# Reordering TensorE and ScalarE work ahead of the first FFN row in a fused scan and FFN kernel

**Profiler page.** The page is one execution under the profiler, slowest core; times in us unless marked ns, Lnnn a source line. Parts: engine busy times, 40 slices in busy tenths (PEclk is TensorE's granted clock), DMA queues, the critical chain, the costliest instruction groups (busy, mean ns, idle before and its releaser), DMA issues.

```text
span 792.9 us, 7932 instructions
## 1 busy us (share of the span) xinstructions
PE 638.0 (80%) x2340; PEld 248.0 (31%) x2340; DVE 647.5 (82%) x767; ACT 565.2 (71%) x818; POOL 557.8 (70%) x298
## 2 busy tenths in 40 slices
PE   6566747788959797999889898987887979777894
PEld 3121212524425232333333332322322323223442
DVE  2489778767878999889989999898989898957763
ACT  3577954757769969687869696959596867656671
POOL 2026468674778979778888887888879797865531
PEclk9766877899888889898969696959595959597997
DMA  4299860545932111132311111134112020000000
GB/s 102 66 269 303 309 184 17 169 133 152 304 110 74 40 54 40 54 86 78 70 47 44 42 52 41 44 93 103 44 42 52 27 54 27 14 13 1 27 14 27
DMA packets 38459, 67.82 MB, mean 86 GB/s; under 512 B 10848, under 2 KB 13408, under 8 KB 36240
## 3 DMA queue, kind: packets, MB, share of 16 engines
q1 hardware_dynamic: 38416, 67.31, 29.7%
HBM read 46.32 MB, written 4.46 MB: 64 GB/s over the span
## 4 chain that ended last, share of the span: by engine, by line
PE 43%; DVE 14%; POOL 14%; ACT 14%; issue 10%; DMA 3%; SPq 1%; ACTq 0%; DVEq 0%; POOLq 0%
PE ring L1484 12%; PE ring L1549 10%; PE y_ps L1462 7%; PE du_ps L1449 5%; DVE hb L1059 5%; POOL up_sb L580 4%; ACT dA L800 3%; POOL hb L602 3%; POOL h L587 3%; PE ring L1387 3%; DVE dbu_ps L1050 2%; POOL hb L580 2%; PE ring L1411 2%; PE ring L1522 2%; ACT up_sb L857 2%
## 5 line engine op out<-in xcount | busy, mean ns | idle before, releaser
L602 POOL TENSOR_TENSOR hb<-hb,bc_rep 128x2048 f32<-128x2048 f32 x63 | 285.1, 4527 | 96.2 <-DVE hb L1059 86.7
L1059 DVE TENSOR_TENSOR_SCAN hb<-dA,dbu_ps 128x1024 f32<-128x1024 f32 x128 | 292.4, 2284 | 10.6 <-ACT dA L800 1.7
L1050 DVE TENSOR_TENSOR dbu_ps<-du_ps,bc_rep 128x1024 f32<-128x1024 f32 x128 | 157.7, 1232 | 39.2 <-PE du_ps L1449 34.4
L800 ACT ACTIVATE dA<-dl_rep,a_neg 128x511 f32<-128x511 f32 x252 | 160.7, 710 | 14.4 <-DMA dl_rep<-delta 9.1
L1449 PE MATMUL du_ps<-du,sel_q 32*128 32x512 f32 x128 | 93.3, 816 | 51.6 <-DVE dbu_ps L1050 51.5
L1462 PE MATMUL y_ps<-hb,sel_s 128*32 128x512 f32 x512 | 123.0, 625 | 1.8 <-POOL hb L602 1.8
L1549 PE MATMUL ring<-w3T,hT 128*128 128x512 fp8e4 x256 | 94.8, 542 | 16.9 <-issue 16.9
L587 POOL TENSOR_TENSOR h<-h,up_sb 128x1024 f32<-128x1024 f32 x24 | 56.6, 2358 | 26.1 <-ACT up_sb L818 26.1
L580 POOL TENSOR_TENSOR up_sb<-h,g3b 128x1024 f32<-128x1024 f32 x24 | 56.3, 2368 | 0.4 <-DVE a L1137 0.4
L1549 PEld LDWEIGHTS ring<-w3T,hT 128*128 128x128 bf16 x256 | 30.5, 127 | 81.5 <-issue 66.4
L554 POOL TENSOR_TENSOR delta<-delta,relu 128x512 f32<-128x512 f32 x15 | 19.0, 1269 | 52.0 <-DVE delta L1029 49.1
(11 more groups left out here) (172 smaller groups left out, 1021.6 us busy)
## 6 DMA issues: line engine op xcount, KB each, us to landing
dl_rep<-delta SPq DMA_DIRECT2D x252, 64.0 KB, 2.0
bc_rep<-bc_scratch SPq DMA_DIRECT2D x32, 256.0 KB, 4.8
h<-in_L_ffn_w_dram SPq DMA_DIRECT2D x8, 1024.0 KB, 7.8
x<-in_L_ffn_w_dram SPq DMA_DIRECT2D x8, 1024.0 KB, 6.5
up_sb<-in_L_ffn_w_dram SPq DMA_DIRECT2D x8, 1024.0 KB, 6.6
xt<-in_x_dram SPq DMA_DIRECT2D x16, 256.0 KB, 3.5
out_dram<-x SPq DMA_DIRECT2D x16, 256.0 KB, 2.0
ctx_nat<-in_ctx_dram SPq DMA_DIRECT2D x4, 512.0 KB, 5.4
```

What stands on the lines that cost most here:

```text
L602: g.tensor_tensor(hb[:, s % 4, :, :], hb[:, s % 4, :, :], c_rep(s // 16), ALU.mult)\
L800: ins = a.activation(dA[:, s % 2, i, 1:L], dl[:, 1:L], ACT.Exp, scale=a_neg[:, s % 16, i:i + 1])
L1050: v.tensor_tensor(dbu_ps[:, :, :], du_ps[:, :].unsqueeze(1).to_broadcast([P, 2, L]), b_rep(b)[:, 2 * half:2 * half + 2, :], ALU.mult).then ...
L1059: v.tensor_tensor_scan(hb[:, s % 4, 2 * half:2 * half + 2, :].rearrange("p a l -> p (a l)"), dA[:, s % 2, 2 * half:2 * half + 2, :].rearra ...
```

**Starting point.**

| what | value |
|---|---|
| time, median of 3 runs (lowest to highest) | 792.21 us (789.86 to 793.18) |
| profiled execution: its own time, span | 794.68 us, 792.9 us |
| PE busy | 638.0 us (80%) |
| DVE busy | 647.5 us (82%) |
| ACT busy | 565.2 us (71%) |
| POOL busy | 557.8 us (70%) |
| mean granted TensorE clock | 0.823 of full speed |
| chain that ended last | PE 43%, DVE 14%, POOL 14%, ACT 14%, issue 10%, DMA 3% |

**Reference program.**

```
x_in  = in_proj_w @ ctx                      # 512 channels, positions along time
u     = silu(causal_conv4(x_in) + conv_b)
dt_lo, B, C = split(x_proj_w @ u)            # 16, 16, 16
delta = softplus(dt_proj_w @ dt_lo + dt_proj_b)
state = state * exp(delta * A) + (delta * u) * B      # scan over 512 positions
y     = (sum_n state * C + D * u) * silu(layernorm(x))
x1    = x + tanh(g_xattn) * y
gate, up = bitlinear(layernorm(x1), w1), bitlinear(..., w2)   # w1, w2: 2048 x 512
out   = x1 + tanh(g_ffn) * bitlinear(silu(gate) * up, w3)
# bitlinear: RMS norm, gain, rows rounded to 8 bits, weights round(tanh(w / mean|w|)) * artanh(mean|w|)
```

**Change tried.** With no FFN row under way (`f < 0`, tiles 0 to 3): TensorE does `sum_states` and the next `bcast_du` in step q = 3 ahead of the context and weight transposes, and ScalarE does `softplus` of the next tile ahead of the exponentials of the next step in q = 1. For tiles 1 to 4 the convolution comes last among TensorE's jobs of q = 1, behind the transpose of `yz`, `bcast_du` and the skip term; the ring order follows.

```diff
+LEARLY = 5
@@ ring_order
             if q == 1:
                 if k + 1 < KQ:
                     jobs.append(("dt", k + 1))
+                pair = [("yzT", k - 1)] if k >= 1 else []
                 if k >= 1 and k + AHEAD < KQ:
-                    jobs.append(("conv", k + AHEAD))
-                if k >= 1:
-                    jobs.append(("yzT", k - 1))
+                    pair.insert(len(pair) if k < LEARLY else 0, ("conv", k + AHEAD))
+                jobs += pair
@@ ScalarE
                         exps(s + 1, [1])
                         if et == ET - 1 and b + 1 < B:
                             xproj_evac(b + 1)
+                    elif q == 1 and f < 0:
+                        softplus(k + 1)
+                        exps(s + 1)
                     elif s + 1 < Q * KQ:
                         exps(s + 1)
@@
                     if q == 1:
-                        if k + 1 < KQ:
+                        if f >= 0 and k + 1 < KQ:
                             softplus(k + 1)
@@ TensorE
                     if q == 1:
                         if k + 1 < KQ:
                             dt_proj(k + 1)
-                        if k >= 1 and k + AHEAD < KQ:
+                        if LEARLY <= k < KQ - AHEAD:
                             convolve(k + AHEAD)
                         if k >= 1:
                             transpose_yz(k - 1)
                         bcast_du(s + 1)
                         skip_term(k)
+                        if 1 <= k < LEARLY:
+                            convolve(k + AHEAD)
@@
+                    if q == 3 and f < 0:
+                        sum_states(2 * k)
+                        bcast_du(s + 1)
                     if q == 3 and et == 2 and b + 2 < B:
                         ctx_transpose(b + 2)
                     transpose_w(s)
                     if q == 2 and f >= 0:
                         transpose_rows(f)
                     if q == 3:
-                        sum_states(2 * k)
                         if f >= 0:
+                            sum_states(2 * k)
                             gate_up(f, 0, s + 1 if s + 1 < Q * KQ else None)
-                        else:
-                            bcast_du(s + 1)
```

**Forecast.** Steps 4 to 17 were taken as bound by hand-overs between in-order engines, no engine full. Of some 15 us added up, about 4.5 to 5 us reach the first FFN row: 792.2 - 5 gives 787.2 us, range 781.5 to 791.5.

**Effect.** The kernel now needs 1.5% less time.

The changed kernel took 781.04 us (median of 4 runs, 779.68 to 783.10) against 792.69 us before (789.86 to 795.08): ratio 0.9848, 95% interval 0.9822 to 0.9875.

A forecast was written before the change was run, and what follows sets the result against it.

The forecast's parts named there:

- the two kinds of wait that go: VectorE's waits for du behind weight transposes (4.97 and 3.01 us), and for softplus behind 2.56 us of exponentials.
- The waits for du at steps 12 and 16 nearly vanish: Broadcasts of du in steps 11 and 15 stood behind weight transposes; VectorE's idle 4.97 and 3.01 us should nearly vanish.
- About 2.5 us from softplus in each of steps 5, 9 and 13: VectorE's softplus part no longer waits behind 2.56 us of ScalarE's exponentials, which still come in time for their scan.
- I count 4 us gained by the x projection, not 7: Transposes put off in step 11 delay the silu the next x projection needs, so 4 us are gained, not 7.
- The transposes of step 13 release the store, 4.4 us earlier: Step 13's transposes release the store to scratch (4.73 us), before the load of C; they come 4.4 us earlier.
- What step 15 saves is lost in the wait for C: GpSimd waits for the load of C (10.19 us), so step 15's saving does not reach the first FFN row.
- What follows should simply start earlier by what is saved: Whatever follows steps 4 to 17 starts earlier by the saving there; 4.5 to 5 us reach the first FFN row.
- The feared outcome: Transposes put off in steps 11 and 15 delay ScalarE's evacuations, silu and x projection: 796 us; slower by over 0.5%: 0.09.

**Why the prediction was wrong.**

It forecast 787.2 us (781.5 to 791.5) and 781.04 us was measured. The direction and the two kinds of wait that go were right. What was mis-sized is the gain that reaches the x projection of batch 1 and, through it, the first FFN row; a gain in later tiles was not foreseen. All gains below are counted from the scan of step 4, so that they leave out the 1.57 us by which the changed kernel's trace was ahead there; two executions of the unchanged kernel differ there by 1.65 us.

**The main cause of the measured outcome.** TensorE's early state sums and ScalarE's early softplus take waits out of one chain: it runs through the x projection of batch 1, the weight transposes of step 13, the store of B and C to scratch and the loads behind it, and ends ahead of the first FFN row. At the scan of step 18, behind those loads, the changed kernel stood 7.50 us ahead (7.87 us in a second trace). With the state sums put back behind the transposes, 0.90 us of that was left and the kernel took 791.09 us; with softplus put back behind the exponentials, 0.83 us and 789.33 us. Each alone on the kernel before gained 5.11 and 3.77 us there (786.84 and 788.96 us). The place of the convolution brought nothing that can be measured beside both: with it ahead again the kernel took 782.37 us. With only one of the two parts the late convolution is a loss of some 3 to 4 us at that scan (0.83 us left of 5.11, 0.90 of 3.77), and why is open. Beside the 7.50 us, the profiled executions differ by the 1.57 us ahead of step 4 and by 3.17 us between the scans of steps 28 and 60, where TensorE's clock differs; 0.68 us were lost between steps 18 and 28.

**The waits for du at steps 12 and 16 nearly vanish: right.** They went from 4.97 and 3.01 us to 1.23 and 0.17 us. The states were ready, as forecast. Behind the second, though, ScalarE's exponentials were late and the scan of step 16 waited 2.01 us for them, so that this scan gained only 1.0 us on that of step 14 (from 10.64 to 11.62 us). They had waited 6.33 us for delta, whose transfer stood behind the store and the load of B in the sync engine's list. ScalarE's row of them:

```profile
193.72 2.55 ACT L801 ACTIVATE dA<-dl_rep,a_neg 128x511 f32<-128x511 f32 x4 [6.33 <-DMA dl_rep<-delta]
```

**About 2.5 us from softplus in each of steps 5, 9 and 13: right in kind, too even in size.** The scan of step 6 gained 1.85 us. In step 9 the scans gained 1.28 us, as the state sum ahead of it took 6.54 us in place of 5.49 us. In step 13 the scan of step 14 gained 4.1 us on the second half of that of step 13. In both steps VectorE had waited 3.31 us for the transposed yz, which stood behind the convolution, and only then 0.59 us for ScalarE, so softplus could give 2.5 us there only together with the later convolution. With softplus first alone the 3.31 us stayed, and the scans gained 1.0 us in step 9.

**"I count 4 us gained by the x projection, not 7": this is the step that failed.** It started at 162.06 us in place of 170.50 us, 8.4 us earlier, of which 6.9 us are the change's and the rest the start's. That is the 3.1 us won by the scan of step 10 and the 3.7 us won between it and the scan of step 12. The prediction let the postponed transposes delay the silu that the projection needs. PE's and then ScalarE's timeline, before and after (L740 and L741 are the silu):

```profile
154.71 1.92 PE L1387 MATMUL ring<-ident,ctx_nat 128*128 128x128 f32 x8
156.41 1.39 PE L1387 MATMUL ring<-ident,h 128*128 128x128 f32 x8
158.62 1.15 PE L1387 MATMUL ring<-ident,h 128*128 128x128 f32 x8 [0.81 <-ACT ctxT L706]
...
169.47 1.09 PE L1449 MATMUL du_ps<-du,sel_q 32*128 32x512 f32 x2 [3.19 <-DVE dbu_ps L1050]
170.50 5.33 PE L1421 MATMUL ring<-u,w_xT 128*48 128x512 f32 x8
...
163.40 0.61 ACT L740 ACTIVATE u<-u 128x512 f32<-128x512 f32 x1
```

```profile
155.87 1.10 PE L1391 MATMUL ring<-ident,ctx_nat 128*128 128x128 f32 x8
156.80 1.91 PE L1391 MATMUL ring<-ident,h 128*128 128x128 f32 x16
158.55 1.88 PE L1415 MATMUL ring<-ctxT,w_inT 128*128 128x512 f32 x4
161.04 1.09 PE L1453 MATMUL du_ps<-du,sel_q 32*128 32x512 f32 x2 [0.61 <-DVE dbu_ps L1054]
162.06 3.63 PE L1425 MATMUL ring<-u,w_xT 128*48 128x512 f32 x8
...
161.99 0.61 ACT L741 ACTIVATE u<-u 128x512 f32<-128x512 f32 x1
```

Before, the projection followed a broadcast that waited for VectorE, until 169.47 us; ScalarE's silu had been done at 164.0 us (it started at 163.40 us and took 0.61 us), so it had 6.5 us of slack even ahead of the projection's first quarter, and only the last one reads it. And the postponed transposes ran from 155.87 to 158.71 us, 2.8 us, where they had taken from 154.71 to 159.77 us before. The silu was done at 162.6 us, which counted from the scan of step 4 is 0.2 us later than before: it did lose the 3.1 us won by step 10, as the prediction feared, but the slack took that up and the projection did not wait.

**The clock gave 1.7 us more at the same place; the prediction had no term for it.** The x projection itself took 3.63 us in place of 5.33 us. The next rows give both kernels' stretch of it, before and after (us, then busy time of PE, PEld, DVE, ACT and POOL with instruction counts, then the granted TensorE clock as a share of full speed, the DMA share and GB/s):

```profile
170.50:176.00 5.50, 5.50 (x11) 1.37 (x12) 5.26 (x3) 0.14 (x1) 3.60 (x1) 0.69 0.00 0
```

```profile
162.00:166.00 4.00, 4.00 (x11) 1.04 (x12) 3.90 (x4) 3.97 (x7) 1.67 (x1) 1.00 1.07 347
```

TensorE had idled 3.19 us before the broadcast ahead of it, and 0.61 us in the kernel after; the level fell from 2.4 to 1.2 GHz for a part of the first stretch and stayed at 2.4 GHz in the second. The Trainium skill, "TensorE: Matmul & The Clock Gate", Part 1, says that "the default state is throttled, and activity releases the throttle"; this pair of rows agrees. With the sums put back, TensorE idled 3.19 us there and the projection took 5.33 us again; with only the early sums it idled 0.61 us and the projection took 3.63 us.

**The transposes of step 13 release the store, 4.4 us earlier: too small, for the most part by the failed step.** The store started 10.8 us earlier, 9.2 us of it the change's: 6.9 us by the start of the x projection, 1.7 us by its clock and 0.6 us between it and the store, where among other things the weight transposes no longer waited 0.39 us for VectorE's softplus.

**"What step 15 saves is lost in the wait for C": right, and more than that was lost.** The scans stood 11.62 us ahead at step 16 and 7.50 us at step 18. GpSimd waited 11.90 us for C in place of 9.09 us, and the load took 2.2 us longer (12.39 us against 10.19). Its issue was 9.7 us earlier, and less these 2.2 us that is the 7.50 us. With the store and the load of B moved ahead of a weight load in the sync engine's list, and no compute engine's list touched, GpSimd's wait fell to 5.04 us, the scan of step 18 came 6.5 us earlier and the kernel took 777.58 us. So the late store took the 4 us back. It did so not by C alone: in a second execution of the changed kernel the load of C took 9.51 us and landed 2.5 us earlier, but GpSimd then waited 2.11 us for VectorE's softplus, and that scan came only 0.37 us earlier.

**"What follows should simply start earlier by what is saved": wrong by 3 us.** Between scans 28 and 60, where the two programs are the same, the changed kernel gained 3.17 us (3.15 us in its second trace); a second trace of the kernel before gained 0.17 us on the first over the same stretch. The granted clock goes with it. From the scan of step 36 to that of step 40, in the kernel before, in the changed kernel, and in the one with the early store, which lacks the gain (columns as above):

```profile
417.00:458.10 41.10, 37.17 (x133) 13.60 (x132) 37.85 (x44) 32.33 (x48) 34.39 (x17) 0.83 0.17 45
```

```profile
407.10:447.40 40.30, 35.96 (x133) 12.96 (x132) 37.86 (x45) 32.23 (x48) 35.15 (x17) 0.87 0.17 46
```

```profile
400.10:441.20 41.10, 37.15 (x134) 13.59 (x132) 37.83 (x45) 32.35 (x48) 34.34 (x17) 0.83 0.16 45
```

At 0.87 the four steps take 40.3 us, at 0.83 they take 41.1 us, and TensorE's busy time differs by 1.2 us. The changed kernel, the three with one part taken away and the one with softplus first alone had the gain; the kernel before, the one with the early sums alone and the one with the early store did not, or had 0.4 us of it. VectorE's and ScalarE's busy times are the same within 0.1 us, so the difference lies in TensorE's speed. What in the earlier steps decides the clock's course is not shown, and the head start at the scan of step 28 does not predict it: kernels with 0.16, 3.33 and 6.82 us of it had the gain, those with 5.98 and 13.68 us did not.

The feared outcome, transposes that hold up ScalarE's evacuations, did not come: in step 11 its evacuations and the silu behind them ended within 0.2 us of where they had, counted from the scan of step 4.

**What to carry to other kernels.**

Moving a block of work behind the hand-over that others wait for gains up to its length if what consumes the block has slack (here the early state sums alone gained 3.24 us at the scan of step 12, and the transposes that they passed had taken 5.1 us); read that slack from the trace (when the consumer's input was done against when the consumer started) and don't assume it is nil. Then follow the gain to the next thing that is not an engine: here a store whose DMA issue stood behind a weight load in an in-order list gave 4 us back, and moving it, with the load of B behind it, was worth 3.5 us more (777.58 against 781.04 us, 3.6 us in the traces at the scan of step 60). Two parts that feed one chain are judged by taking each away and by adding each alone; here taking one away cost 6.6 or 6.7 us at the scan of step 18 and adding it alone gained 3.8 to 5.1 us, since a third part, the late convolution, was there in the one test and not in the other.

**What the runs showed of the hardware.**

Small VectorE instructions can be held for a GpSimd instruction's length. At step 12 two TENSOR_SCALARs of 128x3 elements took 0.16 and 0.17 us in the kernel before, where GpSimd was idle. In the kernel after they fell among GpSimd's work. DVE before, then DVE and POOL after:

```profile
169.24 0.16 DVE L1163 TENSOR_SCALAR at_mask<-wm 128x3 uint32<-128x3 f32 x1
169.43 0.17 DVE L1166 TENSOR_SCALAR at<-at 128x3 f32<-128x3 f32 x1
```

```profile
160.80 0.95 DVE L1167 TENSOR_SCALAR at_mask<-wm 128x3 uint32<-128x3 f32 x1
161.78 1.92 DVE L1170 TENSOR_SCALAR at<-at 128x3 f32<-128x3 f32 x1
...
157.20 4.52 POOL L603 TENSOR_TENSOR hb<-hb,bc_rep 128x2048 f32<-128x2048 f32 x1
161.71 1.96 POOL L631 TENSOR_SCALAR up_sb<-up_sb,w_inv 128x2048 f32<-128x2048 f32 x1
```

They end at 161.75 and 163.70 us, GpSimd's two at 161.72 and 163.67 us. The changed kernel's lead was 6.87 us at the scan of step 12 and 4.33 us at that of step 13, so 2.54 us were lost; with softplus put back behind the exponentials it was 3.7 us (instructions of 2.07 and 1.92 us), and with the state sums put back behind the transposes, where GpSimd was idle, nothing. The Trainium skill, "SBUF — State Buffer", section "Who interferes with whom", says that a tensor_scalar of VectorE in a two-port mode and a GpSimd instruction exclude each other for a whole instruction; these ends agree, though no run here shows which mode the two were in.

The granted clock's course in steps that two programs share can differ from one program to another. Two executions of the changed kernel had the same course (3.17 and 3.15 us gained between the scans of steps 28 and 60). The two of the kernel before had not: from the scan of step 36 to that of step 40 one ran at 0.83 and took 41.1 us, the other at 0.87 and took 40.6 us, though from step 28 to step 60 they agree within 0.17 us. The scan of step 4 came 1.65 us apart in them.

One and the same load of C took 12.39 us in one execution of the changed kernel and 9.51 us in the other.
